# Layer 2 attention on four 64x64 quarters of TensorE, with the work of each head pair in another order

**Profiler page.** How to read it: one execution, slowest core, us unless ns; L and a number is a source line. 1 busy time by engine, 2 the same in 40 slices (tenths; PEclk the granted TensorE clock), 3 DMA queues, 4 the chain that set the end, 5 groups by cost and what they waited for, 6 DMA issues and landing times.

```text
span 2297.3 us, 45179 instructions
## 1 busy us (share of the span) xinstructions
PE 2173.8 (95%) x15856; PEld 1748.1 (76%) x15856; DVE 1344.1 (59%) x2570; ACT 987.8 (43%) x1608; POOL 408.2 (18%) x425
## 2 busy tenths in 40 slices
PE   5888999999999999999999999999799999999998
PEld 4777888777777778777777777777688777877887
DVE  4655656677676565654444453344766677775664
ACT  2443555454444333334333333334344555553443
POOL 1112111332321010111111111111611222220000
PEclk9999999999999999999999999999899999999999
DMA  5000000000000000000000000000000000000000
GB/s 206 9 14 9 11 7 14 8 15 7 14 7 10 19 18 9 18 10 2 6 5 5 0 5 5 5 1 2 15 7 5 12 11 5 9 5 1 23 23 28
DMA packets 17855, 33.30 MB, mean 14 GB/s; under 512 B 1266, under 2 KB 11762, under 8 KB 17138
## 3 DMA queue, kind: packets, MB, share of 16 engines
q1 hardware_dynamic: 17778, 32.25, 4.3%
HBM read 28.06 MB, written 4.19 MB: 14 GB/s over the span
## 4 chain that ended last, share of the span: by engine, by line
PE 76%; DVE 10%; issue 8%; ACT 3%; POOL 2%; DVEq 1%; DMA 0%; ACTq 0%; SPq 0%; POOLq 0%
PE psum L502 20%; PE psum L503 18%; PE psum L504 18%; PE psum L592 3%; PE psum L637 3%; PE psum L601 3%; PE psum L582 2%; PE psum L621 2%; PE psum L690 2%; PE psum L538 2%; DVE h_lo L980 1%; DVE xn L961 1%; PE psum L459 1%; DVE hm L971 1%; DVE pb L1029 1%
## 5 line engine op out<-in xcount | busy, mean ns | idle before, releaser
L502 PE MATMUL psum<-h_hi,w_lo 128*128 128x512 f32 x1152 | 485.0, 421 | 34.8 <-DVE h_lo L980 23.2
L503 PE MATMUL psum<-h_lo,w_hi 128*128 128x512 f32 x1152 | 457.0, 397 | 0.0
L504 PE MATMUL psum<-h_hi,w_hi 128*128 128x512 f32 x1152 | 456.8, 397 | 0.0
L1085 DVE TENSOR_TENSOR hid_lo<-hid,hid_hi 128x512 fp32r<-128x512 f32 x256 | 201.6, 788 | 266.1 <-ACT hid_hi L847 265.9
L502 PEld LDWEIGHTS psum<-h_hi,w_lo 128*128 128x128 f32 x1152 | 218.3, 190 | 94.4 <-issue 29.2
L847 ACT ACTIVATE hid_hi<-hid 128x512 fp32r<-128x512 f32 x256 | 161.8, 632 | 226.0 <-PE psum L504 135.4
L504 PEld LDWEIGHTS psum<-h_hi,w_hi 128*128 128x128 f32 x1152 | 217.8, 189 | 53.6
L503 PEld LDWEIGHTS psum<-h_lo,w_hi 128*128 128x128 f32 x1152 | 218.7, 190 | 39.6
L842 ACT ACTIVATE hid<-psum,vec 128x512 f32<-128x512 f32 x192 | 131.9, 687 | 203.4 <-PE psum L504 202.2
L502 PE MATMUL psum<-hid_hi,w_lo 128*128 128x512 f32 x512 | 203.2, 397 | 6.1 <-DVE hid_lo L1085 3.5
L503 PE MATMUL psum<-hid_lo,w_hi 128*128 128x512 f32 x512 | 201.6, 394 | 0.0
(11 more groups left out here) (117 smaller groups left out, 3921.8 us busy)
## 6 DMA issues: line engine op xcount, KB each, us to landing
stage<-in_w_dram SPq DMA_DIRECT2D x24, 256.0 KB, 2.7
stage<-in_w_dram SPq DMA_DIRECT2D x8, 512.0 KB, 3.6
out_dram<-xres SPq DMA_DIRECT2D x8, 512.0 KB, 2.9
xres<-in_x_dram SPq DMA_DIRECT2D x1, 3584.0 KB, 19.3
modw_mod<-in_modw_dram SPq DMA_DIRECT2D x2, 1536.0 KB, 13.8
stage<-in_w_dram SPq DMA_DIRECT2D x8, 384.0 KB, 3.3
stage<-in_w_dram SPq DMA_DIRECT2D x8, 192.0 KB, 2.4
modw_film<-in_modw_dram SPq DMA_DIRECT2D x1, 1024.0 KB, 7.2
```

The lines of the kernel that those rows point to most:

```text
L502: nc.tensor.matmul(dst, s_lo, m_hi, start=start and j == 0, stop=False)
L503: nc.tensor.matmul(dst, s_hi, m_lo, start=False, stop=False)
L504: ins = nc.tensor.matmul(dst, s_hi, m_hi, start=False, stop=stop and j == len(pairs) - 1)
L1085: nc.vector.tensor_tensor(hid_lo[:, slot, :], hid32[:, slot, :], hid_hi[:, slot, :].bitcast(F32), ALU.subtract).then_inc(sem["hid"], 1)
```

**Starting point.**

- median of 3 runs: 2303.87 us (2302.4 to 2311.68)
- the profiled execution, its own time: 2299.09 us
- its span, first to last instruction: 2297.3 us
- mean granted TensorE clock: 0.992 of full speed
- PE busy (TensorE matmuls): 2173.8 us, 95% of the span
- PEld busy (weight loads): 1748.1 us, 76%
- DVE busy (VectorE): 1344.1 us, 59%
- ACT busy (ScalarE): 987.8 us, 43%
- POOL busy (GpSimd): 408.2 us, 18%
- share of the chain that ended last: PE 76%, DVE 10%, issue 8%, ACT 3%, POOL 2%

**Reference program.**

```python
def _attention(x, W_qkv, W_out, b_out):      # x: (64, 64, 256)
    q, k, v = jnp.split(x @ W_qkv, 3, axis=-1)          # 1024 columns each
    q, k, v = (t.reshape(64, 64, 16, 64) for t in (q, k, v))
    attn = jnp.einsum('bqhd,bkhd->bhqk', q, k) * 64 ** -0.5
    attn = jax.nn.softmax(attn, axis=-1)
    out = jnp.einsum('bhqk,bkhd->bqhd', attn, v).reshape(64, 64, 1024)
    return out @ W_out + b_out
```

**Modification.** The scores of a pair now use all four combinations of row half and column half of the array: the head decides the row half and the PSUM bank, and the sequence decides the column half, so the scores of a pair fill half of each of the banks 2 and 3. The values of a pair are one stage of 32 instructions ("pv2" is gone): the half of the key partitions decides the row half of the array and the bank (4 or 5), the head the column half. The transposed probabilities go through the ring of banks 0 and 1 in place of bank 4. The ring's slots are counted over the whole program. The list for layer 2 becomes: scores, values, (exponential), q, k, transposes, output projection, where the exponential is a stage of its own behind the values, so that ScalarE does it after the copy of the value result. The number of products, their sizes and all sums stay as they are.

```diff
--- before.py
+++ after.py
@@ -110,20 +110,17 @@
                 own("scores", 5)] + mask(0, 1) + [own("probs_t", 4), own("pv", 3), nxt("k", 0), nxt("k_out", 0),
                 own("scores", 6), own("probs_t", 5), own("pv", 4), nxt("q", 0), nxt("q_out", 0),
                 own("scores", 7), own("pv", 5), own("probs_t", 6)]
-    body = [prev("divide", 7), own("scores", 0), own("q", 1), prev("pv", 6), own("k", 1), prev("pv2", 6),
-            prev("probs_t", 7), own("v", 0), prev("proj", 5), prev("pv", 7), own("v", 1), prev("pv2", 7),
-            own("divide", 0), own("scores", 1), own("v", 2), own("v", 3), prev("proj", 6), own("probs_t", 0),
-            own("q", 2), own("share"), own("k", 2), own("v", 4), prev("proj", 7), own("v", 5), own("v", 6),
-            prev("back"), own("v", 7)]
+    body = [prev("divide", 7), own("scores", 0), prev("pv", 6), own("exp", 0), own("q", 1), own("k", 1), prev("probs_t", 7),
+            prev("proj", 6),
+            own("divide", 0), own("scores", 1), prev("pv", 7), own("exp", 1), own("q", 2), own("k", 2), own("probs_t", 0),
+            own("v", 0), prev("proj", 7), own("share"), own("v", 1), own("v", 2), own("v", 3), prev("back"), own("v", 4),
+            own("v", 5), own("v", 6), own("v", 7)]
     for p in range(2, PAIRS):
-        body += [own("divide", p - 1), own("scores", p)]
-        if p < 7:
-            body += [own("q", p + 1), own("pv", p - 2), own("k", p + 1)] + ([nxt("turn")] if p == 6 else [])
-            body += [own("pv2", p - 2), own("probs_t", p - 1)]
-        else:
-            body += [own("pv", 5), nxt("q", 0), own("pv2", 5), nxt("k", 0), own("probs_t", 6)]
-        body += {3: [nxt("stats")], 4: [nxt("norm")], 6: [nxt("split")]}.get(p, [])
-        body += [own("proj", p - 3)] if p >= 3 else []
+        more = [own("q", p + 1), own("k", p + 1)] if p < 7 else [nxt("q", 0), nxt("k", 0)]
+        body += [own("divide", p - 1), own("scores", p), own("pv", p - 2), own("exp", p)] + more
+        body += [nxt("split")] if p == 6 else []
+        body += [own("probs_t", p - 1), own("proj", p - 2)]
+        body += {3: [nxt("stats")], 4: [nxt("norm")], 5: [nxt("turn")]}.get(p, [])
     return body
 
 
@@ -132,19 +129,23 @@
 TABLE_BANKS = (3, 5)
 
 UP_AFTER = {0: [("pv", 0), ("proj", 0)], 1: [("merge", 0), ("proj", 0)],
-            2: [("probs_t", 7), ("proj", 7)], 3: [("merge", 0), ("proj", 0)]}
+            2: [("pv", 7), ("proj", 7)], 3: [("merge", 0), ("proj", 0)]}
 W0_PARTS = 4
 
 
-def fills_of(kind, layer):
+def fills_in(kind, layer, s):
+
+    if s == "turn":
+        return DC
+    if kind == "attn" and s in ("q", "k", "v"):
+        return 2 if layer == 1 and s != "v" else 1
+    return 1 if kind == "attn" and layer == 2 and s == "probs_t" else 0
+
+
+def h_readers(kind, layer):
 
     body = order_of(kind, layer)
-    fills = [("turn", 0), ("turn", 1)]
-    for off in (1, 0, -1):
-        for s, k, o in body:
-            if o == off and s in ("q", "k", "v"):
-                fills += [(s, k)] * (2 if layer == 1 and s != "v" else 1)
-    return fills
+    return [(s, k) for off in (1, 0) for s, k, o in body if o == off and s in ("q", "k", "v")]
 
 
 def counts_of(kind, layer):
...
@@ -153,16 +154,13 @@
              h_hi=2, h=2, out_rows=2, x_done=1)
     if kind == "mlp":
         n = HID * (2 if layer == 1 else 1)
-        c.update({"a_full0": 1, "a_full1": 1, "a_free0": 1, "a_free1": 1,
-                  "s_full0": n // 2, "s_full1": n // 2, "s_free0": n // 2, "s_free1": n // 2,
+        c.update({"s_full0": n // 2, "s_full1": n // 2, "s_free0": n // 2, "s_free1": n // 2,
                   "hid32": HID, "hid_hi": HID, "hid": HID, "down": HID, "gate_in": HID if layer == 1 else 0,
                   "back": 1})
         return c
-    fills = {0: 8, 1: 12, 2: 26, 3: 8}[layer] // 2
-    c.update({"a_full0": fills, "a_full1": fills, "a_free0": fills, "a_free1": fills})
     n = 1 if layer == 0 else PAIRS
     c.update({"s_full0": n - n // 2, "s_full1": n // 2, "s_free0": n - n // 2, "s_free1": n // 2,
-              "row_max": n, "shifted": n * (2 if layer == 0 else 1), "t_full": n, "probs_t": n})
+              "row_max": n, "shifted": n * (2 if layer == 0 else 1), "t_full": 0 if layer == 2 else n, "probs_t": n})
     if layer in (0, 2):
         c.update(probs=n, row_sum=n, row_inv=n, divided=n)
     if layer == 0:
@@ -174,11 +172,12 @@
     if layer == 3:
         c.update(mask_now=2)
     if layer == 2:
-        c.update(q=n, k=n, v=8, pv1=n, o_full=n, o_free=n, att_hi=n, att=n, proj=n, w_full=1)
+        c.update(q=n, k=n, v=8, o_full=n, o_free=n, att_hi=n, att=n, proj=n, w_full=1)
     return c
 
 
 NAMES = sorted({name for ph in PHASES for name in counts_of(*ph)})
+RING = [f"a_{what}{bank}" for what in ("full", "free") for bank in range(2)]
 
 
 def build(nc, x_in, cond_in, mask_k_in, mask_q_in, vec_in, modw_in, weights_in, out, phases=len(PHASES)):
...
@@ -316,9 +315,21 @@
         def by_seq(ap):
             return ap.rearrange("p (b k) -> p b k", k=S)
 
+        def by_half(ap):
+
+            return ap.rearrange("p (t x q) -> p x t q", x=2, q=S)
+
         def over_tokens(per_seq):
 
             return per_seq.unsqueeze(2).to_broadcast([per_seq.shape[0], per_seq.shape[1], S])
+
+        def pair_scores(slot):
+
+            return psum[:, S_BANK:S_BANK + 2, slot * 256:(slot + 1) * 256]
+
+        def pair_heads(slot):
+
+            return psum[:, T_BANK:T_BANK + 2, slot * 256:(slot + 1) * 256]
 
         def modulation(slot, c, b):
             return over_tokens(mod[:, slot + c, bass.ds(b * SEQ, SEQ)])
...
@@ -380,14 +396,30 @@
 
             return isinstance(b, int) and b == 0
 
-        def a_slot(ph, s, k):
-
-            return fills_of(*PHASES[ph]).index((s, k))
+        fill_of, n_fills = {}, [0]
+
+        def count_fills(ph, s, k, b):
+
+            fill_of[ph, s, k, b] = n_fills[0]
+            n_fills[0] += fills_in(*PHASES[ph], s)
+
+        run_phases(count_fills, None)
+
+        def a_slot(ph, s, k, b, u=0):
+
+            if isinstance(b, int):
+                n = fill_of[ph, s, k, b] + u
+                return n % 2, CREDIT + n // 2
+            off = next(o for t, j, o in order_of(*PHASES[ph]) if (t, j) == (s, k))
+            seen = [fill_of[ph, s, k, i + off] for i in range(1, blocks - 1)]
+            step = seen[1] - seen[0]
+            assert step % 2 == 0 and all(y - x == step for x, y in zip(seen, seen[1:])), (ph, s, k, seen)
+            n = seen[0] - (1 + off) * step + u
+            return n % 2, b * (step // 2) + (CREDIT + n // 2)
 
         def rotation(ph, s, k):
 
-            fills = [f for f in fills_of(*PHASES[ph])[2::2] if f[0] in ("q", "k")]
-            return fills.index((s, k)) + 1
+            return [f for f in h_readers(*PHASES[ph]) if f[0] in ("q", "k")].index((s, k)) + 1
 
         def wait_alone(eng, semaphore, value):
 
...
@@ -504,15 +543,16 @@
                     ins = nc.tensor.matmul(dst, s_hi, m_hi, start=False, stop=stop and j == len(pairs) - 1)
                 return ins
 
-            def fill_a(ph, b, n):
-                pe.wait_ge(sem[f"a_free{n % 2}"], n_at(f"a_free{n % 2}", ph, b, n // 2))
-                return acc_a[n % 2]
-
-            def up_rows(ph, b, n, o):
-
-                ins = project(fill_a(ph, b, n), [(weight(ph, "up", kc, o), (h_hi[:, kc, :], h_lo[:, kc, :]))
-                                                 for kc in range(DC)])
-                ins.then_inc(sem[f"a_full{n % 2}"], 1)
+            def fill_a(ph, s, k, b, u=0):
+                bank, at = a_slot(ph, s, k, b, u)
+                pe.wait_ge(sem[f"a_free{bank}"], at)
+                return acc_a[bank], sem[f"a_full{bank}"]
+
+            def up_rows(ph, s, k, b, u, o):
+
+                dst, full = fill_a(ph, s, k, b, u)
+                ins = project(dst, [(weight(ph, "up", kc, o), (h_hi[:, kc, :], h_lo[:, kc, :])) for kc in range(DC)])
+                ins.then_inc(full, 1)
 
             def stage_of(ph, s, k, b):
                 kind, layer = PHASES[ph]
...
@@ -527,30 +567,27 @@
                         pe.wait_ge(w_ready, shares_before(ph + 1))
                     if ph == 1:
                         pe.wait_ge(mod_dve, 6)
-                if is_first(b) and (s, k) in (("probs_t", 0), ("down", 0)):
+                if is_first(b) and (s, k) in (("probs_t", 0), ("pv", 0), ("down", 0)):
 
                     pe.wait_ge(sem["x_done"], n_at("x_done", ph, 0, 1))
                 if s == "turn":
                     pe.wait_ge(sem["normed"], n_at("normed", ph, b, 1))
                     for m in range(DC):
...
@@ -574,13 +611,16 @@
                                                        kk[:, kc, tok], start=kc == 0, stop=kc == DC - 1)
                     elif layer == 2:
                         pe.wait_ge(sem["q"], n_at("q", ph, b, k + 1))
-                        wait_alone(pe, sem["k"], n_at("k", ph, b, k + 1))
-                        for g in range(SEQ):
```

(135 more changed lines are left out.)

47 lines of the change are left out of this document (23 added, 24 removed).

**Outcome.** The edit saved 3.6% of the run time.

The changed kernel takes 2222.49 us (median of 4 runs, 2222.01 to 2224.76) where the one before, on the same chip, takes 2303.14 us: a ratio of 0.9644, with a 95% interval of 0.962 to 0.9668, or 81 us less. The prediction had 2268 us with a range of 2200 to 2285 us: the direction and the range held, but the saving is 81 us where 35 us were forecast.

The account below looks back on a forecast made before the run. The prediction took TensorE's own queue in layer 2's attention as the bound: 0.44 us a pair times 64 pairs is 28 us, plus 7 us of waits, together 35 us saved, giving 2268 us, range 2200 to 2285.

Parts of the forecast that it names:

- the cost of a small instruction: Layer 2 scores and values: columns hardly matter; value instructions fall from 38 to about 34 ns, 0.14 us a pair.
- The alternative: Layer 2: quarters in separate banks overlap fully, scores and values halve, another 69 us, near 2200 us; one chance in four.
- The switches: Between 64x64 work and projections or transposes in layer 2: one saves 0.20 us, another about 0.1 us, per pair.
- The waits: TensorE at the head of each layer 2 block: most of about 1 us a block goes, 7 us together.
- The feared stall of ScalarE's queue: Layer 2, copies and exponential in one queue: stalling 0.5 us more per pair than is saved would give 2335 us.

**Why the saving was twice the forecast.**

**The cause.** A 64x64 quarter of TensorE is taken up for 0.059 us by each of these fp32 instructions, and four quarters work at the same time. The traces show it instruction by instruction: before, most scores start two at a time, 7 ns apart, with 58 or 59 ns from two to two; after the change they start four at a time, with the same 58 or 59 ns from four to four. Before, scores and values used two quarters in turn: 16 instructions (8 rounds of two) took 0.61 us and 32 took 1.08 us. With four quarters 32 instructions are 8 rounds and took 0.62 us. With the changed kernel kept to two quarters and the order of stages, the banks and the number of instructions the same, the scores were back at 1.08 us, the values at 0.93 us, and the kernel took 2266.4 us: of the 81 us, 44 us hang on the other two quarters alone. The Trainium skill (TensorEngine Tiling (Array Packing), Key Properties) says that different tiles can execute weight loads and matmuls in parallel; by that rule the trace agrees, 8 rounds of four in 0.62 us against 8 rounds of two in 0.61 us.

**The whole account of layer 2.** An inner block went from 74.10 to 63.93 us. All of layer 2 went from 593.5 to 516.8 us in the two traces, whose spans differ by 76 us where the medians differ by 81:

| part | how it is read | us per inner block | us in all of layer 2 |
|---|---|---|---|
| rounds | 256 rounds a block become 128, 0.059 us each | -7.5 | -60 |
| waits of TensorE | in the block 0.30 + 0.18 + 0.17 + 0.70 = 1.35 become 0.29 + 1.65 + 0.39 = 2.33; in all 12.9 become 24.6 | +1.0 | +12 |
| switches between 64x64 and 128x128 work | what is left; 23 runs of 64x64 work a block become 8 | -3.7 | -28 |
| sum | | -10.2 | -77 |

The last part is a remainder, 0.23 to 0.25 us for each of some 120 switches saved. Measured by itself, one more switch, with the values moved behind the q projection, cost 0.31 us a pair. The parts are not what each would save alone: taking two quarters away cost 44 us and not 60, in part because the waits shrank by 9 us with them gone.

**The step that failed: the cost of a small instruction.** The prediction divided 1.08 us by 32 and 0.61 us by 16, got 34 and 38 ns, and saw the values of layer 1 take 0.59 us for 16 instructions although they stream 34 columns in place of 64. It concluded that each instruction costs some 34 ns to issue, whatever the array does, and allowed 0.14 us a pair. The observation was right, time did not follow the columns, but the time belongs to the quarter and not to the instruction stream: in all three groups two places of the array took turns, and the division by the number of instructions hid that. The two lengths alone could not decide it. Their difference says that 0.14 us belonged to getting in and out of a group; the other 0.47 us may be 0.029 us for each of 16 instructions or 0.059 us for each of 8 rounds. The starts in the trace of the kernel before could: an instruction started 7 ns behind the one before it, which a floor of 34 ns for each does not allow. The scores and values of a pair fell from 1.08 + 0.61 + 0.61 = 2.30 us to 0.62 + 0.50 = 1.12 us, 1.18 us less, of which the forecast had 0.14 us.

**The alternative** that quarters overlap fully was in the prediction, with a chance of one in four and a time near 2200 us. It was the right mechanism, and the measured time lies inside the stated range, 2200 to 2285 us, because the range reaches down to that time. The kernel stayed 22 us above it for the most part because waits rose by 12 us where 7 us were to go.

**A near match that is partly luck.** The changed kernel kept to two quarters is the case that the forecast had in mind, and it was 37 us faster than the kernel before, where 35 us were forecast (2303.87 less 35 us is 2269 us; 2268 us was stated). The terms were others: scores and values took 2.01 us a pair, 0.29 us less than before and not 0.14, and the entries into projections and transposes gave 0.35 us and not 0.3, while the waits, without that run's unexplained pauses, stayed where they were (13.4 us, 12.9 before) and did not fall by 7 us.

**The switches.** The prediction took 0.20 us for the matmul behind a group and 0.1 us for the transposes, 0.3 us a pair and 19 us in all. The chain shows 0.43 - 0.23 = 0.20 us for the one and 0.59 - 0.44 = 0.15 us for the other. The steady pair shows 7.47 - 5.95 - 16 x 0.059 = 0.58 us, because each run of 64x64 work also costs something on its way in. The mechanism was right, and the term came out at 28 us.

**The waits.** The prediction had some 7 us of waits go. The waits for the value copies went, but a new one of 1.65 us a block came, so the sum rose by 12 us. After the input of the next block is turned, VectorE is late with the subtraction, ScalarE holds the exponential for it, and the copy of q behind it frees the bank for the transposes too late. With the exponential of that pair alone put behind the copy of q the kernel took 2216.53 us, 6 us less, and 0.53 us of the wait remained, for VectorE.

**The feared stall of ScalarE's queue,** 0.5 us a pair more than is saved, did not come: the three longest waits for that queue add up to 18 us, 0.28 us a pair. The order in the queue is one reason. With the exponential put ahead of the value copy, in all pairs from 2 on, the kernel took 2239.98 us, 17 us more: the same wait for the bank rose from 13.1 to 21.2 us, and behind one of the longer pauses the granted clock averaged 0.58 for 4 us.

**What was no cause.** The new layout also separates the row halves into different banks. With each bank written by both row halves, on different partitions, the kernel took 2224.17 us against 2222.49, and the rows of scores and values stayed at 0.62 and 0.50 us.

**What to carry to other kernels.**

Before dividing a group's time by its number of instructions, look at the starts of the single instructions. Starts that come in bunches, one for each place of the array in use, with a long gap between bunches, say that the places are busy and not the stream, so unused quarters are worth having. Two groups of different length then give the cost of a round and, as what is left, that of getting in and out. Put small-tile work of different stages side by side, since a run of it cost 0.23 to 0.31 us in switches here. When the bounding engine gets faster, look for the helper queue that runs late once a block and order it so that the copy that frees a shared bank does not stand behind an operation that waits for a third engine.

**What the runs showed of the hardware.**

- An fp32 instruction on a quarter of the array held it for 0.059 us with 64 columns, and starts on different quarters came 7 ns apart. On two column halves in turn the 16 value instructions of layer 1 with 34 columns took 0.59 us, much the same as 16 with 64 columns (0.61 us). Fewer columns saved almost nothing here.
- The order of issue did not keep quarters idle. With scores issued as one diagonal and then the other, followed by values, both groups took 1.66 us and not the 2.01 us of the run that had two quarters only, and the chain shows value instructions between the last score instructions.
- Two row halves that write one bank on different partitions cost nothing (2224.17 against 2222.49 us).
- Three profiled executions of edited kernels held pauses of TensorE of 3.4 to 3.9 us in layer 2 that the trace puts on nothing, and the granted clock stood at 0.50 for 7 to 10 us with or behind each. They made a block 7 to 9 us longer. Neither trace of the two kernels compared has such a pause in layer 2.
- In the run with the exponential first, one pause of TensorE of 2.15 us was followed by 4 us at a mean granted clock of 0.58, and another of 2.15 us was not. In the changed kernel the window of a whole block, with its pause of 1.65 us, shows 1.00:

```profile
1293.20:1357.10 63.90, 61.53 (x755) 48.88 (x753) 32.96 (x62) 29.67 (x50) 11.36 (x12) 1.00 0.01 4
```
